# A two-layer cross-attention block: queries projected once and spread by DMA, scores in 32-row tiles, numerator and denominator in one product, division in token-major form

## Chip, cores and metric

One core of a Trainium2 chip (trn2). The metric is the device time of the whole kernel in microseconds, lower is better. The engines are PE (TensorE; PEld is its weight load), DVE (VectorE), ACT (ScalarE), POOL (GpSimd) and SP (SyncE, which here only issues DMAs).

## What is computed

Two layers over x of 4 x 512 tokens x 128, with a context of 77 tokens per batch entry, all in fp32. 16 heads of 8 columns.

```python
def attention(q, k, v, tau, delta, Wq, bq, Wk, bk, Wv, bv, Wo, bo):    # both layers
    qh = (q @ Wq.T + bq).reshape(B, L, H, E)                           # B 4, L 512, H 16, E 8
    kh, vh = ...                                                       # from the 77 context tokens
    scores = jnp.einsum('blhe,bshe->bhls', qh, kh)
    scores = scores * tau[:, None, None, :] + delta[:, None, None, :]
    a = jax.nn.softmax(scores / sqrt(E), axis=-1)
    out = jnp.einsum('bhls,bshd->blhd', a, vh).reshape(B, L, D)
    return out @ Wo.T + bo
x = x + attention(layernorm(x), ctx, ctx, ...)
x = x + low_rank_ffn(layernorm(x))        # 128 -> 32 -> 512, gelu, 512 -> 32 -> 128
x = x + attention(layernorm(x), ctx, ctx, ...)
x = x + moe(layernorm(x))                 # 8 experts of 128 -> 512 -> 128, top 2 of each token
```

## The kernel before

The work on one core falls into these stages, in order: a start (first layer norm, keys, queries and maxima of the first batch entry), four attention rounds of layer 0, the low-rank FFN between the layers together with the preparation of layer 1, four attention rounds of layer 1, the end of the routing, and the experts (40 blocks of 128 sorted rows, in a loop). A round r is one batch entry of one layer.

The softmax needs no pass over the scores for its maximum. The stacked operands `qs` and `ks` hold, along the partitions (the contraction), the high and the low half of the queries and keys as three 32-row parts (high, high, low against high, low, high; both operands are of the one-pass type fp32r), then the bias delta, and minus the maximum of each head with a row of a selector. A first product per group of 4 heads and tile of 128 tokens (`("a", c, t)`, line L1100) gives token-major scores of 4 heads x 77, whose maximum over the context DVE takes (L779) into `maxima`. These are transposed on PE (`"mt"`, L1073), copied by ACT into rows 96 to 127 of `qs` (L586), and a DMA on SP (L463) copies them to the other three groups. The second product (`scores`, L1118) then gives transposed scores (77 x 512 tokens) with the maximum already subtracted, and ACT writes their exponential to `probs` (L714).

Per round, four groups of heads each have their own projection by `wq` with columns repeated (L1087, fp32, two matrix records each), an ACT write of the high half (L580) and a DVE write of the low half (L767). `values` (L1132) forms numerator and denominator as two separate products of `probs`, with `vm` and with `ones_v`, into the two banks of `num_den`, as four matmuls side by side in 32-column tiles; ACT copies the banks (`copy_sums`, L593), DVE inverts the denominator in four quarters of 128x128 (`invert`, L789) and multiplies (`normalise`, L794), and `output` (L1152) multiplies by `wo`. `residual` (L800) adds it to x.

Each engine's program is written out by hand. A round has 16 steps of one head; beside each step stand parts of the next round (`FRONT_AT`), the finish of the round before (`finish_steps`), norms, routing (`ROUTE_AT`) and others (`BESIDE`). `BEFORE_0`, `BETWEEN` and `LATE` order the work ahead of, between and after the layers. PSUM holds a ring of 4 banks (`ring`), two banks for the scores (`sc`) and two for `num_den`. The keys of a group are spread to block-diagonal form by DVE and ACT (`spread`, L841 and L635). POOL computes the reciprocal standard deviations, fills constants at the start, adds biases to x (L553) and, at the end, issues 8 indirect DMAs for each batch entry that scatter the rows to the experts (L519), one batch entry after another, each once its places are known (`place`).

Of the kernel before, what the change touches and what calls it, by code (L numbers as in the profile page):

```python
# [14 lines left out]
ONE_ROWS, MAX_ROW = 2, 98  # L15
ROUNDS = LAYERS * BATCH
PROB_SLOTS = 10


RING = 4  # L20
NUM_STEP, DEN_STEP = 5, 7
COPY_STEPS = (4, 5)
STATS_STEP, APPLY_STEPS = 0, (7, 8, 9, 10)
FRONT_AT = {step: [("q", step)] for step in range(GROUPS)}
_tiles = [("a", c, t) for c in range(GROUPS) for t in range(TILES)]
for _step, _n in zip(range(3, 13), (1, 2, 2, 1, 2, 2, 1, 2, 2, 1)):
    FRONT_AT[_step] = FRONT_AT.get(_step, []) + [_tiles.pop(0) for _ in range(_n)]
FRONT_AT[13] = [("mt",)]


def front_at(r, step):

    return [w for w in FRONT_AT.get(step, []) if not (r % BATCH == 1 and w in (("q", 0), ("q", 1)))]


def finish_steps(r):


    return ((6, 9, 12, 13), 14, 15) if (r + 1) % BATCH else ((4, 5, 6, 7), 8, 9)

ROUTE_AT = {(6, 1): [("stats", 0)], (6, 3): [("tile 0", 0)], (6, 4): [("tile 1", 0)], (6, 5): [("tile 2", 0)],
            (6, 6): [("tile 3", 0)], (6, 15): [("transpose", 0)],
            (7, 0): [("stats", 1)], (7, 1): [("logits", 0)], (7, 2): [("exp", 0)], (7, 3): [("choose", 0), ("tile 0", 1)],
            (7, 4): [("tile 1", 1)], (7, 5): [("tile 2", 1)], (7, 6): [("count", 0), ("tile 3", 1)],
            (7, 7): [("place", 0)], (7, 8): [("transpose", 1)], (7, 9): [("logits", 1)], (7, 10): [("exp", 1), ("stats", 2)],
            (7, 11): [("choose", 1)], (7, 14): [("count", 1)], (7, 15): [("place", 1)]}
# [5 lines left out]
QUERY_DMAS, KEY_DMAS, VALUE_DMAS, FFN_DMAS, MOE_DMAS = 3, 2, 4, 6, 10  # L54

def maxima_parts(r, warm=0):

    return [item for i in range(3, 13, 2) for item in [("maxima", r, range(i, i + 2))] + [("warm", 1)] * warm]

BEFORE_0 = [("apply", 0), ("tr", 0), ("q", 0, 0), ("k", 0, 0), ("q", 0, 1), ("k", 0, 1), ("q", 0, 2), ("k", 0, 2),
            ("q", 0, 3), ("k", 0, 3), ("spread", 0, 0), ("v", 0, 0), ("stats", 1), *maxima_parts(0, warm=1),
            ("apply", 1), ("front", 0, range(13, HEADS)), ("warm", 1), ("tr", 1), ("warm", 1), ("q", 1, 0), ("q", 1, 1),
            ("spread", 0, 1), ("v", 0, 1)]  # L70
BESIDE = {(0, 13): [("spread", 0, 2), ("v", 0, 2)], (0, 14): [("tr", 2)],
# [9 lines left out]
           *maxima_parts(4)[0:1], ("fp", 3), *maxima_parts(4)[1:2], ("fq", 2), ("hidden", 3), *maxima_parts(4)[2:3], ("fo", 2),  # L81
           *maxima_parts(4)[3:4], ("fq", 3), *maxima_parts(4)[4:5], ("fo", 3), ("apply", 9), ("exp table",),
           ("front", 4, range(13, HEADS)), ("warm", 1), ("tr", 5), ("q", 5, 0), ("q", 5, 1), ("v", 1, 3), ("spread", 1, 3)]

TOKENS = BATCH * SEQ
# [1309 lines left out]
```

## Time and profile before

| | us |
|---|---|
| median of 3 runs | 412.21 |
| lowest and highest | 407.8 and 414.93 |
| profiled execution, its own time | 407.23 |
| span of that execution | 405.1 |

| engine | busy us | share |
|---|---|---|
| PE | 330.1 | 81% |
| PEld | 195.4 | 48% |
| DVE | 247.4 | 61% |
| ACT | 208.7 | 52% |
| POOL | 125.3 | 31% |

The span is the time from the first to the last instruction; the execution's own time is 2.1 us above it. Busy shares are means over stages with different limits, so the stages have to be read one by one.

### The profile page before, as it was taken

To read this page: it belongs to the slowest core of one execution; us is meant where nothing else is said; L and a number is where in the kernel's file an instruction comes from. 1 tells how busy PE (TensorE), PEld (TensorE's weight loads), DVE (VectorE), ACT (ScalarE), POOL (GpSimd) and SP (SyncE) were. 2 spreads that over 40 slices of the span, in tenths; PEclk is the share of its full clock that TensorE was granted. 3 is DMA by queue.
4 is the path that set the end of the run, shared out by engine and by line. 5 is a ranking of instruction groups with operands and counts; after the bars stand their busy time and mean duration, and the time that the engine had idled before them with its cause. 6 is when DMAs were issued, how large, how long until landed. Compare 5 with 4: busy or idle time off the path is not lost.

```text
span 405.1 us, 7106 instructions
## 1 busy us (share of the span) xinstructions
PE 330.1 (81%) x1904; PEld 195.4 (48%) x1905; DVE 247.4 (61%) x734; ACT 208.7 (52%) x488; POOL 125.3 (31%) x156
## 2 busy tenths in 40 slices
PE   7087899999989857879999997963869999999930
PEld 3044434444433243534344443332428999999930
DVE  3948574878676567856485867675703454555515
ACT  1041567767567823476676665322003676767730
POOL 3912020202022051120301012776730544544540
PEclk9668999999999889999999999796797999999985
DMA  8385100000000000000000000111221222222117
GB/s 222 116 318 252 21 0 20 2 19 2 20 3 0 0 0 2 0 19 2 19 2 19 2 19 9 52 51 39 95 66 44 73 70 63 76 65 74 48 39 306
DMA packets 14604, 22.79 MB, mean 56 GB/s; under 512 B 3563, under 2 KB 9838, under 8 KB 14286
## 3 DMA queue, kind: packets, MB, share of 16 engines
q1 hardware_dynamic: 11678, 16.35, 12.8%
q0 software_dynamic: 2336, 5.30, 4.2%
q10 hardware_dynamic: 560, 0.78, 0.7%
q8 instruction: 14, 0.23, 0.2%
q14 instruction: 16, 0.13, 0.1%
HBM read 14.78 MB, written 7.21 MB: 54 GB/s over the span
## 4 chain that ended last, share of the span: by engine, by line
PE 63%; DVE 12%; POOL 7%; issue 6%; ACT 6%; DMA 5%; SPq 1%; DVEq 0%; ACTq 0%; POOLq 0%
PE num_den L1132 14%; PE num_den L1189 10%; PE sc L1197 9%; PE sc L1118 7%; PE ring L1087 7%; POOL sorted_rows L519 6%; PE ring L1100 4%; PE ring L1073 3%; DVE xn L754 3%; PE ring L1152 2%; DVE maxima L779 2%; DMA wq<-in_wq 2%; PE sc L1215 2%; DMA probs<-results 1%; PE ring L1182 1%
## 5 line engine op out<-in xcount | busy, mean ns | idle before, releaser
L714 ACT ACTIVATE probs<-sc 77x512 f32<-77x512 f32 x128 | 73.0, 587 | 43.1 <-PE sc L1118 42.8
L688 ACT ACTIVATE probs<-num_den,e_b 128x128 f32<-128x128 f32 x160 | 45.6, 368 | 50.2 <-PE num_den L1189 50.2
L1118 PE MATMUL sc<-qs,ks 114*77 114x512 f32 x128 | 59.5, 482 | 2.9 <-ACT probs L714 2.9
L525 POOL TENSOR_SCALAR ln_var<-ln_mv 128x4 f32<-128x4 f32 x16 | 3.9, 243 | 184.9 <-DVE ln_mv L745 184.8
L779 DVE TENSOR_REDUCE maxima<-ring 128x4 f32<-128x308 f32 x128 | 52.6, 469 | 12.9 <-PE ring L1100 12.7
L564 POOL DMA_INDIRECT results<-probs,goes_to x40 | 40.0, 999 | 53.8 <-ACT probs L678 53.2
L1189 PE MATMUL num_den<-xs,hid 128*128 128x128 f32 x320 | 44.5, 284 | 0.7 <-DVE hid L984 0.7
L1197 PE MATMUL sc<-w,probs 128*128 x320 | 44.4, 282 | 0.7 <-ACT probs L688 0.7
L767 DVE SCALAR_TENSOR_TENSOR qs<-ring,bqs,qs 32x512 fp32r<-32x512 f32 x32 | 23.9, 748 | 30.4 <-ACT qs L580 29.9
L1100 PE MATMUL ring<-ks,qs 98*128 98x308 f32 x128 | 37.9, 360 | 4.5 <-DVE vm L855 2.6
L1189 PEld LDWEIGHTS num_den<-xs,hid 128*128 128x128 f32 x320 | 40.5, 199 | 1.6 <-DVE hid L984 1.0
L1118 PEld LDWEIGHTS sc<-qs,ks 114*77 114x77 f32 x128 | 18.5, 149 | 46.1 <-ACT probs L714 32.5
L1197 PEld LDWEIGHTS sc<-w,probs 128*128 128x128 f32 x320 | 39.1, 193 | 1.2 <-issue 0.9
L979 DVE COPY xs<-ring 128x128 f32<-128x128 f32 x40 | 11.7, 291 | 44.4 <-PE ring L1182 44.4
L519 POOL DMA_INDIRECT sorted_rows<-hid,slots x32 | 31.4, 981 | 20.7 <-DVE slots L940 11.9
L1132 PE MATMUL num_den<-probs,vm 128*32 128x512 f32 x256 | 34.4, 609 | 2.9 <-ACT sums L593 2.8
L1215 PE MATMUL sc<-zeros 128*128 128x512 f32 x64 | 34.8, 682 | 1.4 <-DVE zeros L1004 1.4
L1087 PE MATMUL ring<-xt,wq 128*128 128x512 f32 x64 | 34.0, 624 | 1.4 <-ACT xt L621 1.4
L1132 PE MATMUL num_den<-probs,ones_v 128*32 128x512 f32 x256 | 34.9, 618 | 0.0
L1100 PEld LDWEIGHTS ring<-ks,qs 98*128 98x128 f32 x128 | 24.1, 194 | 15.4 <-issue 5.1
L580 ACT ACTIVATE qs<-ring,bqs 96x512 fp32r<-96x512 f32 x32 | 21.8, 683 | 11.8 <-PE ring L1087 11.8
L789 DVE RECIPROCAL rden<-sums 128x128 f32<-128x128 f32 x28 | 25.0, 926 | 2.7 <-ACT sums L593 2.6
(138 smaller groups left out, 445.2 us busy)
## 6 DMA issues: line engine op xcount, KB each, us to landing
w<-in_w SPq DMA_DIRECT2D x2, 2048.0 KB
hid<-sorted_rows SPq DMA_DIRECT2D x40, 72.0 KB, 1.8
probs<-results SPq DMA_DIRECT2D x4, 512.0 KB, 4.9
qs<-qs SPq DMA_DIRECT2D x8, 192.0 KB, 2.8
x<-in_x SPq DMA_DIRECT2D x4, 256.0 KB, 4.5
out<-x SPq DMA_DIRECT2D x4, 256.0 KB, 2.4
results<-probs,goes_to POOLq DMA_INDIRECT x40, 2.3
sorted_rows<-in_pad_rows SPq DMA_DIRECT2D x1, 576.0 KB
```

The costliest lines, as they stand in the source:

```text
L519: pool.indirect_dma_start(out=sorted_rows, out_offset=bass.IndirectOffsetOnAxis(ap=to, axis=0), in_=xm[:, b % 2, t], in_offset=None).then_ ...
L564: pool.indirect_dma_start(out=results, out_offset=bass.IndirectOffsetOnAxis(ap=goes_to[:, u:u + 1], axis=0), in_=ys[:, u], in_offset=None) ...
L688: ins = nc.scalar.activation(ht[:, u % 2, i], num_den[:, u % 2, 128 * i:128 * i + 128], ACT.Relu, bias=e_b1[:, bass.ds(e[u] * FF_BLOCKS + ...
L714: nc.scalar.activation(probs[0:CTX, g % PROB_SLOTS], sc[0:CTX, g % 2], ACT.Exp).then_inc(exp_done, 1)
L779: drains(nc.vector.tensor_reduce(maxima[:, s, t, col:col + PER_GROUP], src, AX.X, ALU.max), "a", r, c, t)
L1087: fills(nc.tensor.matmul(bank("q", r, c), wq[:, l, c], xt[:, s], start=True, stop=True), "q", r, c)
L1100: fills(nc.tensor.matmul(bank("a", r, c, t)[:, 0:PER_GROUP * CTX], qs[0:98, s, c, 128 * t:128 * t + 128], ks[0:98, b, c].rearrange("p j k ...
L1118: nc.tensor.matmul(sc[0:CTX, g % 2], ks[0:STACK, b, c, j], qs[0:STACK, s, c], start=True, stop=True).then_inc(scores_ready, 1)
L1132: ins = nc.tensor.matmul(out, w, probs[:, (g + c) % PROB_SLOTS], start=(j == 0), stop=(j == PER_GROUP - 1), tile_position=(0, 32 * c))
L1189: ins = nc.tensor.matmul(num_den[:, u % 2, 128 * i:128 * i + 128], w1_own[:, u % 2, 128 * i:128 * i + 128], xs[:, u % 2], start=True, stop ...
L1197: ins = nc.tensor.matmul(sc[:, u % 2, 0:DIM], ht[:, u % 2, i], w2[:, bass.ds(e * FF + i * DIM, DIM)], start=(i == 0), stop=(i == FF_BLOCKS ...
L1215: nc.tensor.matmul(sc[:, 0], zeros[:, 0:128], zeros[:], start=True, stop=True)
```

## The change

Queries and keys are projected once for all 16 heads. ACT writes the high half `qh` and DVE the low half `ql` (each 128 x 512), and SP spreads them by three DMAs (`spread_q`) so that each group of heads has, in each of four 32-row strips (one for each head of the group), its 8 query rows as high, high, low and spare rows; keys likewise once per layer (`spread_k`). The spare rows hold delta and minus one; row 31 of each strip receives the maximum (`spread_max`, one DMA per round). The scores of a head are a product over 32 rows in the strip of that head. The maxima product keeps its size (now 128 rows) and takes block-diagonal keys `ka`, which POOL copies for each round (`keys_for`; DVE for the first). `vm` gets 16 columns of values and one of ones for each head pair, so that one product per group of heads gives numerator and denominator (`nd`, one bank, two halves per round). ACT copies a half (`evac`), PE transposes it (`nt`), DVE inverts 128x32 and multiplies 128x256 in token-major form (`norm`), PE transposes back (`bt`), ACT copies (`ot`). A round has 8 steps of two heads. PSUM is divided anew: `ring` 2 banks, `mring` 2 banks for `ON_MAX_RING`, `sc` 3, `nd` 1. `queries` slots go from 2 to 3. POOL's fills are fewer and placed apart, `probs` is no longer cleared, layer-norm applications 2 and 4 move from ACT to DVE, and the loads of the expert weights are issued after `spread_max(3)` on SP. `NORM_ORDER` and the experts' loop stay; the loop's first product uses `mring` in place of `num_den`.

```diff
-RING = 4
-NUM_STEP, DEN_STEP = 5, 7
+STEPS = HEADS // 2
+Q_SLOTS, SC_BANKS = 3, 3
+RING, MAX_RING = 2, 2
+ON_MAX_RING = ("a", "mt", "fq", "fo")
+A_NEXT = {0: range(6, 9), 1: range(9, 11), 2: range(11, 12), 3: range(12, 14), 4: range(14, 16)}
+A_AFTER_NEXT = {6: range(0, 3), 7: range(3, 6)}
-ON_VECTOR = (0, 1, 5, 6, 7, 8, 9)
+ON_VECTOR = (0, 1, 2, 4, 5, 6, 7, 8, 9)
...
+BEFORE_0 = [("k", 0), ("kh", 0), ("apply", 0), ("kl", 0), ("stats", 1), ("tr", 0), ("xt", 0), ("q", 0), ("qh", 0), ("ql", 0),
+            ("warm", 1), ("apply", 1), ("first ka",), ("warm", 1), ("tr", 1), ("xt", 1), ("q", 1), ("qh", 1), ("warm", 1),
+            *[item for i in range(0, 16, 2) for item in [*tiles_of(0, range(i, i + 2)), ("warm", 1)]],
+            ("ql", 1), ("mt", 0), ("mx", 0), ("v", 0, 0), ("stats", 2), ("apply", 2), ("tr", 2), ("xt", 2), ("warm", 1),
+            *tiles_of(1, range(6))]
+BETWEEN = [("values", 3, 3), ("evac", 3, 1), ("fp", 2), ("hidden", 0), ("nt", 3, 1), ("norm", 3, 1), ("bt", 3), ("fq", 0), ("hidden", 1),
+           ("ot", 3), ("o", 3), ("resid", 3), ("fo", 0), ("stats", 8), ("stats", 7), ("fq", 1), ("hidden", 2), ("apply", 8),
+           ("tr", 4), ("xt", 4), ("q", 4), ("qh", 4), ("ql", 4), ("fo", 1), ("apply", 7), ("ftr", 3), ("fp", 3), ("stats", 9),
+           ("fq", 2), ("hidden", 3), ("apply", 9), ("fo", 2), ("tr", 5), ("xt", 5), ("q", 5), ("qh", 5), *tiles_of(4, range(4)),
+           ("fq", 3), *tiles_of(4, range(4, 8)), ("fo", 3), *tiles_of(4, range(8, 16)), ("exp table",), ("mt", 4), ("mx", 4),
+           ("ql", 5), ("stats", 10), ("apply", 10), ("tr", 6), ("xt", 6), ("v", 1, 3), *tiles_of(5, range(6))]
+
+def round_step(r, p):
+    items = [("scores", r, 2 * p), ("scores", r, 2 * p + 1), ("exp", r, 2 * p), ("exp", r, 2 * p + 1)]
+    ...
+    if p == 5 and following:
+        items += [("mt", r + 1), ("mx", r + 1)]
+    if p in A_NEXT and following:
+        items += tiles_of(r + 1, A_NEXT[p])
+    if p == 0 and after:
+        items += [("q", r + 2)]
+    if p == 1 and b:
+        items += [("values", r - 1, 3)]
+    ...
+    if p == 2 and b:
+        items += [("evac", r - 1, 1), ("nt", r - 1, 0), ("norm", r - 1, 0)]
+    ...
...
+            def spread_q(r):
+                s = r % Q_SLOTS
+                if r >= Q_SLOTS:
+                    sp.wait_ge(scores_ready, HEADS * (r - Q_SLOTS + 1))
+                else:
+                    sp.wait_ge(qs_set[s], 1)
+                sp.wait_ge(q_high, r + 1)
+                for copy in (0, 1):
+                    sp.dma_start(qs[copy:128:4, s].bitcast(f32), qh[:].bitcast(f32)).then_inc(q_hi_rep, 16)
+                wait_drained(sp, "q", r)
+                sp.dma_start(qs[2:128:4, s].bitcast(f32), ql[:].bitcast(f32)).then_inc(q_lo_rep, 16)
+
+            def spread_max(r):
+                wait_drained(sp, "mt", r)
+                sp.dma_start(qs[MAX_AT:128:32, r % Q_SLOTS].bitcast(f32), mx[0:HEADS].bitcast(f32)).then_inc(max_rep, 16)
...
+            norm(0)
+            wait_xn(pool, 0)
+            set_queries(1)
+            norm(1)
+            set_values()
+            nc.gpsimd.memset(ka[:, 1].bitcast(f32), 0.0).then_inc(ka_set, 1)
+            keys_for(1)
...
+            def scores(r, h):
+                l, b, g, c, j = r // BATCH, r % BATCH, HEADS * r + h, h // PER_GROUP, h % PER_GROUP
+                if h == 0:
+                    pe.wait_ge(max_rep, 16 * (r + 1))
+                ...
+                if g >= SC_BANKS:
+                    pe.wait_ge(exp_done, g - SC_BANKS + 1)
+                group = slice(32 * j, 32 * j + 32)
+                nc.tensor.matmul(sc[0:CTX, g % SC_BANKS], ks[group, l, c, b * CTX:(b + 1) * CTX], qs[group, r % Q_SLOTS, c],
+                                 start=True, stop=True).then_inc(scores_ready, 1)
...
+                ins = nc.tensor.matmul(nd[32 * j:32 * j + 32], vm[0:CTX, b, c, j],
+                                       probs[0:CTX, (HEADS * r + PER_GROUP * c + j) % PROB_SLOTS],
+                                       start=(c % 2 == 0), stop=(c % 2 == 1), tile_position=(0, 32 * j))
...
+            def normalise(r, half):
+                wait_full(dve, "nt", r, half)
+                own = bank("nt", r, half).rearrange("p (g i) -> p g i", i=32)
+                ...
+                nc.vector.reciprocal(rden[:, half], own[:, :, 16:18]).then_inc(rden_done, 1)
+                ...
+                drains(nc.vector.tensor_tensor(...), "nt", r, half)
```

## Rows read from the trace of the kernel before

**Rows 1.** Busy time by stage, four stretches; columns are named in the first line.

```profile
core 0: us, PE busy (x) PEld busy (x) DVE busy (x) ACT busy (x) POOL busy (x), PEclk, DMA share, GB/s
0.00:46.40 46.40, 29.71 (x77) 15.35 (x79) 28.42 (x65) 9.42 (x17) 17.84 (x22) 0.82 0.60 202
46.40:134.80 88.40, 81.94 (x471) 34.58 (x469) 62.60 (x172) 63.09 (x122) 14.45 (x23) 1.00 0.04 8
134.80:179.00 44.20, 32.41 (x144) 18.05 (x144) 30.84 (x83) 21.85 (x35) 8.06 (x11) 0.92 0.02 5
179.00:260.90 81.90, 76.62 (x444) 33.44 (x442) 55.45 (x156) 52.01 (x103) 17.89 (x28) 0.96 0.06 15
```

**Rows 2.** Busy time in one round's length of layer 0, the same columns.

```profile
75.30:96.70 21.40, 20.90 (x122) 9.32 (x122) 17.52 (x43) 15.65 (x30) 2.94 (x5) 1.00 0.05 10
```

**Rows 3.** Groups of instructions in that round's length; the last part is idle time before them.

```profile
L714 ACT ACTIVATE probs<-sc 77x512 f32<-77x512 f32 x16 | 9.2, 588 | 5.1 <-PE sc L1118 5.0
L1118 PE MATMUL sc<-qs,ks 114*77 114x512 f32 x16 | 7.7, 485 | 0.0
L779 DVE TENSOR_REDUCE maxima<-ring 128x4 f32<-128x308 f32 x16 | 6.5, 467 | 1.3 <-PE ring L1100 1.3
...
L1132 PE MATMUL num_den<-probs,vm 128*32 128x512 f32 x32 | 4.3, 605 | 0.2 <-ACT sums L593 0.2
L1132 PE MATMUL num_den<-probs,ones_v 128*32 128x512 f32 x32 | 4.3, 605 | 0.0
L1087 PE MATMUL ring<-xt,wq 128*128 128x512 f32 x8 | 4.1, 592 | 0.0
L789 DVE RECIPROCAL rden<-sums 128x128 f32<-128x128 f32 x4 | 3.7, 934 | 0.0
...
L767 DVE SCALAR_TENSOR_TENSOR qs<-ring,bqs,qs 32x512 fp32r<-32x512 f32 x4 | 3.0, 748 | 0.7 <-ACT qs L580 0.6
L580 ACT ACTIVATE qs<-ring,bqs 96x512 fp32r<-96x512 f32 x4 | 2.7, 682 | 0.5 <-PE ring L1087 0.5
...
L1073 PE MATMUL ring<-ident,maxima 128*128 128x128 f32 x4 | 0.7, 287 | 0.3 <-DVE maxima L779 0.3
```

**Rows 4.** Timeline of PE, a numerator group and what follows; start us, us, what.

```profile
74.22 1.06 PE L1132 MATMUL num_den<-probs,vm 128*32 128x512 f32 x8 [0.15 <-ACT sums L593]
75.22 0.46 PE L1118 MATMUL sc<-qs,ks 114*77 114x512 f32 x1
75.51 0.30 PE L1100 MATMUL ring<-ks,qs 98*128 98x308 f32 x1
```

**Rows 5.** Timeline of the start: POOL's last fill, the first norm, first maxima, first scores.

```profile
13.93 6.72 DVE L754 TENSOR_SCALAR xn<-x,ln_mv,ln_rstd 128x128 f32<-128x128 f32 x4
...
16.20 4.36 POOL L511 MEMSET probs<- 64x5120 f32 x1
...
33.11 0.95 PE L1100 MATMUL ring<-ks,qs 98*128 98x308 f32 x3 [2.59 <-DVE vm L855]
...
46.44 0.71 PE L1118 MATMUL sc<-qs,ks 114*77 114x512 f32 x2
```

**Rows 6.** DMA issues: KB each and median us to landing.

```profile
qs<-qs SPq DMA_DIRECT2D x8, 192.0 KB, 2.8
```

**Rows 7.** Busy time where the granted clock falls in the last round, columns as in rows 1.

```profile
250.00:252.00 2.00, 0.92 (x7) 0.92 (x8) 0.96 (x4) 0.00 (x0) 1.28 (x1) 0.94 0.00 0
252.00:254.00 2.00, 2.00 (x12) 2.00 (x11) 0.69 (x1) 0.00 (x0) 1.40 (x3) 0.50 0.18 65
```

**Rows 8.** Timeline of PE: first maxima of round 4, first scores of rounds 4 and 7.

```profile
157.20 1.03 PE L1100 MATMUL ring<-ks,qs 98*128 98x308 f32 x3
...
175.76 0.71 PE L1118 MATMUL sc<-qs,ks 114*77 114x512 f32 x2
...
238.00 0.70 PE L1118 MATMUL sc<-qs,ks 114*77 114x512 f32 x2
```

**Rows 9.** Chain of waits, in order of time: first and last piece of the scatter.

```profile
250.72 1.33 POOL sorted_rows L519
...
297.33 2.30 DMA sorted_rows<-hid,slots
```

More of the change, by code:

```diff
@@ L31, in front_at @@
[L31 to L48, printed above, removed]
@@ new lines @@
+B2, B3, LAST = BATCH - 2, BATCH - 1, ROUNDS - 1
+LATE = [("values", LAST, 3), ("evac", LAST, 1), ("route", "place", 1), *(("route", "tile %d" % t, B2) for t in range(TILES)),
+        ("nt", LAST, 1), ("norm", LAST, 1), ("bt", LAST), ("ot", LAST), ("route", "transpose", B2), ("o", LAST), ("resid", LAST),
+        ("route", "stats", B3), ("route", "logits", B2), ("route", "exp", B2), ("warm", 2), ("route", "choose", B2),
+        ("route", "count", B2), ("route", "place", B2), *(("route", "tile %d" % t, B3) for t in range(TILES)),
+        ("route", "transpose", B3), ("route", "logits", B3), ("route", "exp", B3),
+        ("route", "choose", B3), ("route", "count", B3), ("route", "place", B3)]
@@ L344, in pixart_blocks, with use_of @@
-        uses += [u for stage, b in LATE for u in route_uses(stage, b)]
-        at = {u: i for i, u in enumerate(uses)}
+        mring_full = [sem(f"mring_full{i}") for i in range(MAX_RING)]
+        mring_drained = [sem(f"mring_drained{i}") for i in range(MAX_RING)]
+        def use_of(item):
+            kind, *which = item
+            if kind == "route":
+                name = {"transpose": "rt", "logits": "rl", "count": "rc"}.get(which[0])
+                return (name, which[1]) if name else None
+            return item if kind in ("k", "v", "q", "tr", "a", "mt", "nt", "bt", "o", "ftr", "fp", "fq", "fo") else None
@@ L609, in stage @@
                 elif kind == "apply" and which[0] not in ON_VECTOR:
-                    n, t = which
+                    n, tiles = which[0], which[1:] or range(TILES)
                     s, b = ln_slot(n), n % BATCH
@@ L1052, in _ @@
+            for item in SCHEDULE:
+                stage(*item)
             block_table()
@@ L1217, in stage @@
             def stage(kind, *which):
[L1218 to L1227 removed]
+                if kind == "scores":
+                    scores(*which)
+                elif kind == "a":
+                    maxima_of(*which)
+                elif kind == "values":
+                    values(*which)
+                elif kind == "o":
+                    output(*which)
+                elif kind == "route":
+                    route(*which)
@@ L1228, in stage @@
                 elif kind == "warm":
                     keep_warm(*which)
+                elif kind == "q":
+                    r, = which
+                    if r == 0:
+                        pe.wait_ge(query_in, 16)
+                    wait_drained(pe, "tr", r)
+                    wait_bank(pe, "q", r)
+                    fills(nc.tensor.matmul(bank("q", r), wq[:, r // BATCH], xt[:, r % 2], start=True, stop=True), "q", r)
+                elif kind == "mt":
+                    r, = which
+                    wait_drained(pe, "a", r, HEADS - 1)
+                    wait_drained(pe, "a", r, HEADS - 2)
+                    wait_bank(pe, "mt", r)
+                    for t in range(TILES):
+                        ins = nc.tensor.transpose(bank("mt", r)[0:HEADS, 128 * t:128 * t + 128], maxima[:, r % 2, t], ident[:])
+                    fills(ins, "mt", r)
+                elif kind == "nt":
+                    r, half = which
+                    pe.wait_ge(nd_copied, 2 * r + half + 1)
+                    wait_bank(pe, "nt", r, half)
+                    for t in range(TILES):
+                        part = slice(128 * t, 128 * t + 128)
+                        ins = nc.tensor.transpose(bank("nt", r, half)[:, part], nds[:, half, part], ident[:])
+                    fills(ins, "nt", r, half)
+                elif kind == "bt":
+                    r, = which
+                    wait_drained(pe, "nt", r, 0)
+                    wait_drained(pe, "nt", r, 1)
+                    wait_bank(pe, "bt", r)
+                    transposes(otok, "bt", r)
```

837 lines of the change are left out of this document (373 added, 464 removed), and 4 rows, old and new, of the table BESIDE.

## Prediction

> **What bounds the kernel now.** I read busy time by stage first, because the page's shares mix stages with different limits [rows 1]. The reader is to see that in both attention layers PE is busy for almost the whole stretch (81.9 of 88.4 us, 76.6 of 81.9) while ACT and DVE stand near 65 to 75%. In the start and between the layers no engine is full: those are chains of single steps. Next, one round's length alone [rows 2]: PE 20.9 of 21.4 us, DVE 17.5, ACT 15.7. So what PE is given per round is what a round costs, until ACT or DVE come level. Third, the groups of that round [rows 3]: they price what is removed. Then the timelines of the start [rows 5] and of the gap and the last round [rows 8], and the chain of waits at the end [rows 9]: from the first scatter at 250.7 POOL issues one indirect DMA after another to 297.3, so the 46.6 us behind the first known places belong to POOL and to no part of the attention.
>
> **Part by part: PE in a round.** Removed: three of four projections, 4.1 x 3/4 = 3.1 us, and one of two product series over `probs`, 4.3 us [rows 3]. Added: two times four transposes of the numerator and denominator and four back; four transposes cost 0.7 [rows 3], so 2.1. Maxima product, `output` and the other transposes stay. The 16 score products keep 512 columns and one record each; a product over 32 rows isn't in the trace. The nearest row is the same product over 114 rows: 0.29 us from its start to that of the next instruction [rows 4]. If two neighbours in different strips run at the same time, as the four 32-column tiles do in part (eight records of about 0.6 us each within 1.06 us [rows 3, 4]), the 16 would save up to 16 x 0.29 / 2 = 2.3 us; if each change of array shape costs about what a start behind such a group adds (0.29 against the 0.21 that 512 columns take at 2.4 GHz, so 0.1), and weights can't be loaded ahead across it (another 0.15 at 20 changes a round, estimated as half of a score's distance), they cost up to 4 more. I take nothing for both: 20.9 - 3.1 - 4.3 + 2.1 = 15.6 us, ends 13.3 and 19.6.
>
> A rule of the Trainium skill speaks against this part: "TensorEngine Tiling (Array Packing)", Key Properties, says that changing the tiling mode drains TensorE. The trace agrees in that the scores behind a group of column tiles start 1.0 us after it, not overlapped with it [rows 4]; by the rule the upper end of the two would be nearer, and by the speedup table of the same page (up to four tiles at once) the lower one.
>
> **ACT in a round.** Three of four writes of the high half go: 2.7 x 3/4 = 2.0; the copy `ot` comes, one more 512-column copy of about 0.6 (the exponential's mean [rows 3]). The two copies of sums stay as `evac`. 15.7 - 2.0 + 0.6 = 14.3, and about 1.5 less where the round has no spread of keys and no norm on ACT. **DVE**: three of four low halves (3.0 x 3/4 = 2.2) and the four quarters of the inverse (3.7) go; per half an inverse of 32 columns (0.93/4 = 0.23) and a product of 256 (half of 0.75 to all of it) come, together about 1.3: 17.5 - 2.2 - 3.7 + 1.3 = 12.9. Both are below PE's 15.6, ACT by little. **POOL** copies four blocks of 308 columns per round; its fill of 5120 columns took 4.36 us [rows 5], so 0.3 each at least and, at three times that, 1 us: 1 to 4 us per round on an engine with 18 us idle in the round [rows 2]; nothing.
>
> **Length of a round.** In each step of two heads I took the longest of PE, ACT and DVE in the written order: steps 1, 3, 5 and 7 hold a product series (1.07), steps 3 and 5 transposes too (step 3 on PE 2.4, step 5 on ACT two exponentials and two copies, 2.4), the others 1.5 to 2.0; sum 16.2 to 16.4. The maxima ring has two banks in place of four, so three maxima in a step make PE wait once for DVE; before, PE lost 0.5 a round to all waits. I take 16.3. The queue of SP: `spread_q(r + 2)` is issued in steps 2 and 3 and used from step 6, `spread_max` is issued in step 5 and used at the next step 0. With 2.8 us to landing [rows 6], for 192 KB, and perhaps 5 for three of 256 KB, both lie within two to three steps of 2 us; nothing on the path. If that cover were gone, each round would wait 1 to 2 us.
>
> Layer 0: 88.4 [rows 1] becomes 4 x 16.3 less about 1 for the first round, which has nothing to finish: 64. That is -24. Three rounds of layer 1: from 175.8 to 238.0 is 62.2 [rows 8]; three at 16.3 are 49. -13.
>
> **The start.** The first norm was applied from 13.93 to 20.65, 4.4 of it under POOL's fill of `probs` [rows 5]. That fill is gone, others wait until the norm is applied, and the scale needs `small` only. The norm ends near 8.5 to 10.5, ten to twelve us earlier. Behind it, in place of the four projections, four keys and spreads (12.5 us to the first maxima at 33.1): transpose and copy 1.7, projection 1 to 2, high and low 1.4, two or three DMA issues 1.2 to 1.8, landing 3 to 5: about 10. First maxima near 19. Then 16 maxima with 8 filler products, some of them at 1.2 GHz, 9 to 10 us (8.6 before), then in DVE's and PE's order low half, values, the third norm with POOL's two round trips, transposes, projection's copy, six maxima of the next round: 9. First scores near 38 against 46.4. -8, ends -14 and 0. The rule "SBUF — State Buffer", Who interferes with whom, of the Trainium skill (one holder of the port pair that VectorE and GpSimd share, for a whole instruction) would say the same of the removed fill; the trace agrees, with 6.72 us for four instructions of the first norm.
>
> **Between the layers.** From 134.8 [rows 1] to the first scores at 175.8 [rows 8]: 41 us. The inverse is 3 us shorter, but ACT's eight gelus stand ahead of `ot` as before they stood beside the inverse; nothing won there. One projection in place of four wins 2, the wait for the spread costs 4; the first maxima now stand behind the fourth FFN block and `q(5)`, so near 28 us into the gap against 22.4 [rows 8], but with little FFN work left among them. Behind them stands `ql(5)` on DVE, its DMA, then that of the maxima in the same queue, and six maxima of round 5 ahead of the first scores. 43 to 45 against 41: +3, ends -2 and +8.
>
> **The end.** Round 7 to the first scatter is 12.7 us (238.0 to 250.7 [rows 8, 9]). Four steps and DVE's selection give 10 to 12: -1 to -2, I take -2. Behind it the chain is POOL's, untouched. The experts are the same.
>
> Sum: -24 - 13 - 8 + 3 - 2 = -44. Span 405.1 - 44 = 361, and 2.1 us around it: 363, against 407.2 of the profiled execution, a factor of 0.89. The median of the runs shown is 5 us above that execution, so the same factor from the median gives 367; I state 363, and the difference is in the range.
>
> **Rivals.** *The scores run side by side, and ACT is the bound.* For it: column tiles overlap already. PE falls to 13.3, ACT at 13 to 14 sets rounds of 14.5. Seven and a half rounds at 1.8 less: -13, about 350. Against: only two neighbours, and full-array maxima between the pairs. Chance 0.2.
>
> *PE doesn't get the 7 us, as changes of shape and short waits take it.* Three array shapes per step, weights not loaded ahead, two-bank rings, DMAs that land late. Rounds of 18.5 to 19: +2.4 x 7.5 = 18, about 381. For it: the start behind a column group, and ACT, DVE and PE are all above 75% and wait for each other in a fixed order. Against: the old order lost only 0.5 a round. Chance 0.2.
>
> *The clock falls in the rounds; slower than before.* In the last round PE is busy 0.92 of 2 us, and the granted clock goes from 1.00 through 0.94 to 0.50, that is 1.2 GHz; with PE at 2.00 of 2.00 at that clock everything on it takes twice as long [rows 7]. If the eight rounds ran at 0.50, PE's 15.6 would be about 29 with the waits, against 21.4: +7.6 x 7.5 = +57 in place of -37, so some 455. [...] Against: between the layers PE was busy 32.4 of 44.2 us and the mean clock was still 0.92 [rows 1], and a round would have PE at 15.6 of 16.3. Chance 0.04.
>
> *It doesn't do what it says, the kernel stays near 407*: the chain of DMAs sets each round (spread of queries, maxima, scores in a row rather than two rounds ahead). Then each round costs PE's maxima and scores and two landings, 20 or more. Against: three slots of `qs`. Chance 0.04.
>
> **Chances and range.** Forecast (355 to 373) 0.52, faster rival 0.20, slower gain 0.20, no gain 0.04, slower 0.04. The range takes in both neighbours without their far tails: 344 to 387; -14 and -2 at the good ends of start and gap lie in it, as do 0 and +8. A change under 2% can't be told from none for this kernel: faster 0.93, same 0.03, slower 0.04.
>
> **What would show it.** The round's length: distance of successive `spread_max` DMAs near 16.3 (14.5 and 18.7 for the rivals). PE's busy time per round 15 to 16, `values` groups four per round at 1.07. Starts of neighbouring scores under 0.1 us apart if they overlap, 0.25 if not. First scores at 38; the gap between the layers 44; from the first scatter to the last 46.6 as before. Granted clock 1.00 in the rounds. It is wrong if ACT waits for scores more than 2 us a round, if the first maxima of a round wait for the queries' DMA, or if the gap between the layers grows by more than 8 us.

## The result, and the profile after

The changed kernel takes 452.19 us (median of 4 runs, 448.03 to 456.68) against 411.64 us of the kernel before (407.8 to 414.93): a ratio of 1.0985, 95% interval 1.0849 to 1.1122. It is slower by a tenth, where 363 us were forecast. Ratios and intervals, here and below, leave out executions in the chip's slower state (of these four, the one of 456.68 us). The profiled execution has a span of 450.1 us against 405.1.

Where the 45.0 us lie, as differences of marks in the two timelines (before: [rows 1, 5, 8, 9] and its first FFN block at 135.06; after: 45.48, 144.44, 203.76, 279.02, 343.24):

| stretch | before | after | difference | forecast |
|---|---|---|---|---|
| to the first scores | 46.4 | 45.5 | -1.0 | -8 |
| layer 0, to the first FFN block | 88.6 | 99.0 | +10.4 | -24 |
| FFN block to first scores of round 4 | 40.7 | 59.3 | +18.6 | +3 |
| rounds 4 to 6 | 62.2 | 75.3 | +13.1 | -13 |
| first scores of round 7 to the last scatter | 59.3 | 64.2 | +4.9 | -2 |
| the rest (experts) | 107.8 | 106.9 | -0.9 | 0 |

First view: busy time by stage of the changed kernel, which answers to [rows 1]; the figure behind POOL is the granted clock as a share of 2.4 GHz.

```profile
0.00:46.00 46.00, 33.02 (x85) 16.18 (x86) 28.97 (x78) 5.72 (x11) 18.59 (x31) 0.85 0.33 109
46.00:136.00 90.00, 83.71 (x326) 35.50 (x330) 39.12 (x118) 45.01 (x88) 16.72 (x28) 0.62 0.22 85
136.00:204.00 68.00, 46.20 (x174) 23.68 (x173) 28.48 (x89) 22.07 (x37) 15.27 (x24) 0.70 0.07 24
204.00:300.00 96.00, 93.07 (x334) 40.32 (x332) 36.14 (x115) 47.51 (x95) 14.23 (x24) 0.52 0.06 22
```

Before, the two attention layers stood at 1.00 and 0.96 [rows 1]; now they stand at 0.62 and 0.52, with PE busy for 93% and 97% of the stretch. DVE's and ACT's busy time fell, as the change meant it to. PE does less work in the rounds and takes longer over it. The next view, PE alone in windows of 4 us (length, busy time and records, granted clock, DMA), shows where the clock went.

```profile
32.00:36.00 4.00, 0.89 (x7) 1.00 0.46 142
36.00:40.00 4.00, 0.10 (x1) 0.67 0.33 97
40.00:44.00 4.00, 3.68 (x10) 0.50 0.00 0
44.00:48.00 4.00, 3.40 (x11) 0.97 0.02 4
48.00:52.00 4.00, 2.77 (x14) 0.88 0.14 52
52.00:56.00 4.00, 4.00 (x16) 0.50 0.39 145
...
84.00:88.00 4.00, 4.00 (x18) 0.50 0.01 4
...
112.00:116.00 4.00, 3.40 (x15) 0.50 0.00 0
116.00:120.00 4.00, 4.00 (x24) 0.59 0.30 63
120.00:124.00 4.00, 3.97 (x20) 1.00 1.01 407
```

PE waited at 33 to 40 and the clock fell to 0.50; full transposes and maxima raised it; then the rounds began, it fell again, and from 52 to 116 it stayed at 0.50 (1.2 GHz) while PE was busy 3.4 to 4.0 of each 4 us. It rose at the end of round 2, and only round 3 ran at 1.00. Layer 1 is the same from 204 to 296, without the rise. The groups of round 1 (69.1 to 97.4) answer to [rows 3]:

```profile
L689 ACT ACTIVATE probs<-sc 77x512 f32<-77x512 f32 x17 | 9.2, 589 | 20.2 <-PE sc L1122 20.2
L1110 PE MATMUL mring<-ka,qs 128*128 128x308 f32 x17 | 8.4, 566 | 1.0 <-DVE maxima L872 1.0
L1135 PE MATMUL nd<-probs,vm 77*32 77x512 f32 x32 | 7.7, 1061 | 0.0
L872 DVE TENSOR_REDUCE maxima<-mring 128x4 f32<-128x308 f32 x16 | 7.1, 477 | 16.9 <-PE mring L1110 16.9
L1122 PE MATMUL sc<-qs,ks 32*77 32x512 f32 x16 | 5.7, 704 | 0.0
```

ACT waits 20.2 us of 28.3 for scores and DVE 16.9 for maxima: PE alone sets the round. 32 value products take 7.7 us where the same number took 4.3 [rows 3]. The price of a pair of scores at both clocks is in PE's timeline, first in round 1, then in round 3:

```profile
72.75 0.71 PE L1122 MATMUL sc<-qs,ks 32*77 32x512 f32 x2
73.38 0.88 PE L1110 MATMUL mring<-ka,qs 128*128 128x308 f32 x2
74.19 1.94 PE L1135 MATMUL nd<-probs,vm 77*32 77x512 f32 x8
...
124.58 0.46 PE L1122 MATMUL sc<-qs,ks 32*77 32x512 f32 x2
...
126.72 1.07 PE L1135 MATMUL nd<-probs,vm 77*32 77x512 f32 x8 [0.50 <-issue]
```

At 1.00 two neighbours in different strips take 0.46 us, two scores of before took 0.71 [rows 5]: they do overlap. At 0.50 they take 0.71 us, what two full-speed scores took before, and the gain is gone.

### The profile page after: what moved, and what is told of

Read it like the earlier page. It is cut to its first block, busy times and chain, and to the rows that moved or that the text cites. A ratio compares the mean times of both kernels' runs of the same rounds, so it can differ in the third digit from the quotient of the medians.

```text
span 450.1 us, 6654 instructions
## 1 busy us (share of the span) xinstructions
PE 371.1 (82%) x1688; PEld 213.9 (48%) x1689; DVE 205.0 (46%) x677; ACT 184.3 (41%) x444; POOL 133.9 (30%) x180
## 4 chain that ended last, share of the span: by engine, by line
PE 70%; DVE 13%; POOL 6%; issue 4%; ACT 3%; DMA 2%; DVEq 0%; SPq 0%; POOLq 0%; ACTq 0%
PE nd L1135 12%; PE mring L1110 9%; PE mring L1183 9%; PE sc L1191 8%; PE sc L1122 8%; PE sc L1209 4%; PE ring L1100 4%; DVE maxima L872 3%; POOL sorted_rows L594 3%; PE ring L1144 3%; PE ring L1245 3%; PE ring L1230 3%; DVE xn L832 3%; PE mring L1237 1%; PE ring L1282 1%
## 5 line engine op out<-in xcount | busy, mean ns | idle before, releaser
L872 DVE TENSOR_REDUCE maxima<-mring 128x4 f32<-128x308 f32 x128 | 56.5, 476 | 78.1 <-PE mring L1110 77.0
L1110 PE MATMUL mring<-ka,qs 128*128 128x308 f32 x128 | 59.7, 538 | 8.3 <-DVE maxima L872 7.1
L791 ACT ACTIVATE probs<-mring,e_b 128x128 f32<-128x128 f32 x160 | 45.7, 368 | 50.1 <-PE mring L1183 50.1
L1135 PE MATMUL nd<-probs,vm 77*32 77x512 f32 x256 | 57.2, 983 | 1.2 <-ACT nds L715 0.6
L1110 PEld LDWEIGHTS mring<-ka,qs 128*128 128x128 f32 x128 | 31.1, 273 | 45.7 <-DVE maxima L872 22.0
L1183 PE MATMUL mring<-xs,hid 128*128 128x128 f32 x320 | 44.5, 284 | 0.5 <-DVE hid L1041 0.5
L1122 PE MATMUL sc<-qs,ks 32*77 32x512 f32 x128 | 42.5, 649 | 0.7 <-ACT probs L689 0.7
L1183 PEld LDWEIGHTS mring<-xs,hid 128*128 128x128 f32 x320 | 40.5, 199 | 1.4 <-DVE hid L1041 0.8
L1122 PEld LDWEIGHTS sc<-qs,ks 32*77 32x77 f32 x128 | 12.5, 185 | 41.1 <-issue 32.8
L1036 DVE COPY xs<-ring 128x128 f32<-128x128 f32 x40 | 11.7, 292 | 44.2 <-PE ring L1176 44.2
L1100 PE MATMUL ring<-ident,xn 128*128 128x128 f32 x48 | 10.9, 368 | 21.8 <-DVE xn L832 16.3
L1209 PEld LDWEIGHTS sc<-zeros 128*128 128x128 f32 x68 | 15.2, 236 | 15.5 <-issue 14.4
L1041 DVE COPY hid<-w 128x512 f32 x40 | 17.4, 435 | 4.3 <-PE mring L1183 2.2
```

What stands on the lines that cost most here:

```text
L791: ins = nc.scalar.activation(ht[:, u % 2, i], mring[:, u % 2, 128 * i:128 * i + 128], ACT.Relu, bias=e_b1[:, bass.ds(e[u] * FF_BLOCKS + i, ...
L872: drains(nc.vector.tensor_reduce(maxima[:, r % 2, t, c::GROUPS], src, AX.X, ALU.max), "a", r, i)
L1100: ins = nc.tensor.transpose(bank(*u)[:, 128 * t:128 * t + 128], src[:, t], ident[:])
L1110: fills(nc.tensor.matmul(bank("a", r, i)[:, 0:PER_GROUP * CTX], qs[:, r % Q_SLOTS, c, 128 * t:128 * t + 128], ka[:, r % 2, c], start=True, ...
L1122: nc.tensor.matmul(sc[0:CTX, g % SC_BANKS], ks[group, l, c, b * CTX:(b + 1) * CTX], qs[group, r % Q_SLOTS, c], start=True, stop=True).then ...
L1135: ins = nc.tensor.matmul(nd[32 * j:32 * j + 32], vm[0:CTX, b, c, j], probs[0:CTX, (HEADS * r + PER_GROUP * c + j) % PROB_SLOTS], start=(c ...
```

## The experiments

The theory formed from these rows: products that fill few of the array's 128 rows (scores over 32, values over 77; called short below, the others full) don't keep, or don't restore, the high clock, however busy they keep PE. The rivals: a PE that is busy all the time is throttled; PE's waits ahead of the rounds alone are to blame; the new order of the work costs the time, and the clock only follows.

**Each form alone.** A program of PE's products only; each kind after ten full products, then once more after PE has idled for 8.3 us.

> This kernel computes nothing of the reference: it copies x to the output and runs eight kinds of product on PE alone, each as 10 full fp32 products of 128x512 (filler), then a stretch of the kind (11 to 12 us of work at 2.4 GHz), an idle stretch of 6 to 7 us in which PE waits for DVE, and the kind again. Kinds in order: one-pass (fp32r) products over 128 rows and 77 columns; the same over 32 rows in four strips in turn; over 32 rows always in the first strip; fp32 products in four 32-column tiles over 128 rows; the same over 77 rows; fp32 transposes; one-pass products over 128 rows with 308 moving columns; fp32 projections 128x512. Theory A (the granted clock follows how much of the array's height takes part, not how long PE is busy): the strip kinds fall to 0.50 within their first stretch and stay there in the second, though PE is busy throughout; the full-height kinds stay at 1.00 and rise again after the idle stretch; 77 rows lie between. Theory B (a PE that is busy keeps its clock, and in the changed kernel something else, idle time, lowered it): all kinds hold 1.00 in the first stretch and rise in the second. Also read here: the distance of two 32-row products, 0.21 us if they follow each other and half of that or less if strips overlap.

Windows of 3 us, PE alone: four strips in turn after the idle (L205 there, from 73.2 to 77.9), then products of 32 rows from one strip (L210), then value tiles of 77 rows after the idle (L217):

```profile
75.00:78.00 3.00, 2.93 (x41) 0.77 0.00 0
...
87.00:90.00 3.00, 3.00 (x14) 1.00 0.00 0
90.00:93.00 3.00, 3.00 (x9) 0.50 0.00 0
...
120.00:123.00 3.00, 3.00 (x9) 0.50 0.00 0
...
210.00:213.00 3.00, 3.00 (x20) 0.50 0.00 0
```

The products of one strip lost the high clock with PE busy 3.00 of 3.00 us on both sides of the fall. Value tiles of 77 rows held 1.00 as long as they had it, but after the idle stayed at 0.50 for their whole second stretch (207.5 to 228.2). With everything over 128 rows (score shape, value tiles, maxima, transposes, projections) the clock rose again within the second stretch. Four strips in turn held 1.00 for their first 3.3 us. After the idle they began at 0.50 (73.2), and the clock rose while they alone ran: it stood at 0.50 up to 76.0 and at 1.00 from 76.5 to their end at 77.9. The products of these two kinds are the same 32 rows high; the difference is that four strips overlap in time and one doesn't. So the theory has to speak of the rows that are filled at the same time, and not of the height of a product. A busy PE is no protection, and two different behaviours exist: losing the clock, and not regaining it.

**One form put back at a time.** Full scores in the changed kernel (each sums over the four heads of its group, since the other strips' keys are not zeroed, so the output is another one; the number and size of the other instructions stay):

```diff
-                group = slice(32 * j, 32 * j + 32)
-                nc.tensor.matmul(sc[0:CTX, ...], ks[group, l, c, ...], qs[group, r % Q_SLOTS, c],
+                nc.tensor.matmul(sc[0:CTX, ...], ks[:, l, c, ...], qs[:, r % Q_SLOTS, c],
```

> The changed kernel with its score products over all 128 rows of the group (the four strips of a group are summed, so each head's softmax is that of the sum of four heads: the output is another one), everything else the same. Theory A1 (the 32-row scores are what lowers the clock): granted clock near 1.00 in the attention rounds, a round of 16 to 17 us, total 360 to 375. Theory A2 (the values over 77 rows, or the missing projections, are enough to hold it down): the clock stays near 0.50 in the rounds and the time within 2% of the changed kernel's 452. Theory C (changes of array shape cost the time, not the clock): a gain of some 5 to 10 us with the clock unchanged.

Full values (`probs` rows above 77 cleared once on POOL):

```diff
-  matmul(nd[32 * j:...], vm[0:CTX, b, c, j], probs[0:CTX, ...], ...)
+  matmul(nd[32 * j:...], vm[:, b, c, j], probs[:, ...], ...)
```

> The changed kernel with the value products over all 128 rows (rows 64 to 127 of probs are cleared once by GpSimd, 4.4 us beside the start), scores still over 32 rows. Theory A1 (scores lower the clock): no change, 450 to 456, clock 0.50 in the rounds. Theory A2 (the 77-row values do): clock near 1.00 in the rounds, total 360 to 375. If both count: in part, clock between, 400 to 440.

And the reverse, the kernel before with its values over 77 rows:

```diff
-  w = vm[:, b, PER_GROUP * c + j] if which == "num" else ones_v[:, j]   # probs[:, ...]
+  w = vm[0:CTX, b, PER_GROUP * c + j] if ... else ones_v[0:CTX, j]      # probs[0:CTX, ...]
```

> The kernel before with only its value products (numerator and denominator) over 77 rows in place of 128; the result is the same. Theory A2 (77 rows hold the clock down): granted clock falls in the rounds, from 1.00 to 0.5 to 0.8, time 440 or more. Theory A1 (the 32-row scores do it): clock 1.00 in the rounds, time within 1% of 411.6.

Measured: full scores 397.62 us (0.9709 of before, 0.9632 to 0.9786); full values 410.81 (0.9956, 0.9818 to 1.0094); before with short values 414.64 (1.0127, 1.005 to 1.0203). Restoring either form takes 41 to 55 us off the changed kernel's time, though it adds rows to the product and takes no work away. The mean clocks of the profiled executions are 0.869, 0.851 and 0.901, against 0.705 of the changed kernel and 0.920 of the kernel before. Short values beside scores over 114 and maxima over 98 rows cost nothing in the rounds: layer 0 takes 88.6 us there, as before, at a clock of 1.00, and rounds 4 to 6 take 62.2. What this profiled execution has above that of before, 7.2 us, is 5.8 us in POOL's scatter (52.4 against 46.6 us from its first piece to its last), which the edit doesn't touch. So the large loss takes both short forms together.

**All products full, the keys masked.** The keys of the scores come from `ka`, where the other heads' strips are zero; it gets a third slot and its row 31. The values take 128 rows, as above.

```diff
+  matmul(sc[0:CTX, ...], ka[:, r % 3, c, CTX * j:CTX * j + CTX], qs[:, r % Q_SLOTS, c], ...)
-  group = slice(32 * j, 32 * j + MAX_AT)      # what is copied into ka
+  group = slice(32 * j, 32 * j + 32)
```

> The changed kernel with every product of a round over all 128 rows again: the scores take their keys from ka, where the other three heads of a group are zero (a third slot of ka, its row 31 copied too), and the values take 128 rows of vm and probs. Theory (the clock falls because the 32-row scores and the 77-row values fill too little of TensorE's rows): with both gone the granted clock of the stages is .90 or more, rounds take about 17 us (before 18.3 to 21.7, changed kernel 23 to 28), and the time is 375 to 388. Rival 1 (each of the two costs only a part and the rest of the loss lies in the new order of the work or in the copies): one of them alone gave 398 and 411, both together stay at 395 or above, at a clock of .85 to .87. Rival 2 (the restored clock exposes ScalarE's exps as the bound): rounds of 16 us at clock 1.00, with PE idle between pairs, 370 to 380.

396.99 us, 0.9696 of before (0.9626 to 0.9766), clock 0.866. The theory's 375 to 388 was too low, and the first rival's words ("stay at 395 or above, at a clock of .85 to .87") fit the numbers: full values add nothing once the scores are full (0.9709 and 0.9696), while full scores take 2.6% off, some 11 us, once the values are full (0.9956 to 0.9696), so short scores cost about that much by themselves. The rounds are what the theory said: the first exponentials of rounds 1 to 3 come 17.9 and 17.5 us apart, those of rounds 5 to 7 17.5 and 16.5. What kept the time up is elsewhere: from the first FFN block to the scores of round 4 it takes 59.7 us, as the changed kernel does (59.3), against 40.7 before. So the new order of the work between the layers costs about 19 us, with the lower clock that goes with its waits (0.73 in this stretch, in e5 as in the changed kernel, against 0.92 before); short products have no part in it.

**More work on PE.** The changed kernel with each maxima product issued twice.

```diff
+  nc.tensor.matmul(bank("a", r, i)[...], qs[...], ka[:, r % 2, c], start=True, stop=True)
   fills(nc.tensor.matmul(bank("a", r, i)[...], qs[...], ka[:, r % 2, c], ...), "a", r, i)
```

> The changed kernel with each of its 128 full-height maxima products issued twice into the same bank: 128 products of work that nothing needs, .22 us each at 1.00 and .44 at .50, or 28 us and 56 us of PE in all. Theory (the clock follows how many of the array's rows and columns the products fill): the added full-height work lifts the granted clock above the changed kernel's .705, to .80 or more, and the time is below its 452, some 410 to 440. Rival 1 (a PE that is busy all the time is throttled for that): the clock stays at .70 or falls, and the time rises by the added work, to 480 to 500. Rival 2 (the scores and values alone decide, whatever stands between them): clock as it was, the same 480 to 500.

427.41 us (423.41 to 434.41), clock 0.816. With 128 products more, PE's busy time in the profiled execution falls from 371.1 to 344.3 us and the kernel is 25 us faster than the changed one. Both rivals of that run expected 480 us or more; they fall.

**Mixtures.** PE's products alone again, mixed as a round mixes them; the idle is 8.3 us here too.

> Products alone, no other engine in their way: six mixtures, each run as 10 groups after ten full products at 1.00, then again as 8 groups after an idle of about 6.6 us. A group is what a round of the kernel issues for four heads: two scores, two maxima products, two scores, two maxima, four values. Mixture 1 is the changed kernel's (32-row scores, 77-row values), 2 has full scores, 3 full values, 4 both, 5 the changed kernel's with four maxima for two, 6 the changed kernel's without maxima. Theory of the filled rows: 1 and 6 fall to .50 and stay there after the idle, 4 holds 1.00 and rises from .50, and 2, 3 and 5 lie between (they hold longer or rise where 1 does not). Rival (a single product's form decides, the worst in the mixture): every mixture with a 32-row score falls, 1, 3, 5 and 6, and only 2 and 4 hold. Rival (it is a question of PE's idle time in the kernel alone): all six hold 1.00 while PE is busy.

Windows of 4 us, PE alone: the changed kernel's mixture warm and after the idle, full scores after the idle, full values after the idle, the doubled maxima warm and after the idle.

```profile
40.00:44.00 4.00, 4.00 (x25) 1.00 0.00 0
48.00:52.00 4.00, 0.00 (x0) 0.61 0.00 0
56.00:60.00 4.00, 4.00 (x16) 0.50 0.00 0
84.00:88.00 4.00, 4.00 (x15) 0.50 0.00 0
...
140.00:144.00 4.00, 4.00 (x27) 0.87 0.00 0
144.00:148.00 4.00, 4.00 (x29) 1.00 0.00 0
...
208.00:212.00 4.00, 4.00 (x24) 0.84 0.00 0
212.00:216.00 4.00, 4.00 (x26) 1.00 0.01 4
...
320.00:324.00 4.00, 4.00 (x30) 1.00 0.01 4
...
388.00:392.00 4.00, 4.00 (x17) 0.50 0.00 0
```

This is the main finding in one view. The changed kernel's mixture kept 1.00 for its whole first stretch (to 45.5), and after the idle it ran its whole second stretch, from 54 to 92, at 0.50 with PE full. With full scores, or full values, or both, the clock was back at 1.00 within 8 us of the restart. The theory's detail was partly wrong: mixtures 1 and 6 don't fall by themselves, they only fail to rise; 3 rises like 2 and 4; and 5, the doubled maxima, did not rise in this test, though in the kernel the same doubling gave back part of the clock.

**The order, with full and with short products.** The starts of both layers reordered: the first scores no longer stand behind the third norm and six maxima of the next round; the maxima of round 4 no longer behind the last FFN blocks, which fill the wait for the spread; POOL's fills go ahead of the norm that they disturbed, and the DMA of the first maxima goes ahead of a load of x.

```diff
-  ("stats", 2), ("apply", 2), ("tr", 2), ("xt", 2), ("warm", 1), *tiles_of(1, range(6))]
+  ("stats", 2), ("warm", 3)]        # the rest moved into steps 0 to 2 of round 0
-  ... ("q", 5), ("qh", 5), *tiles_of(4, range(4)), ("fq", 3), *tiles_of(4, range(4, 8)), ("fo", 3), ...
+  ... ("stats", 9), *tiles_of(4, range(4)), ("fq", 2), ("hidden", 3), ... ("mt", 4), ("mx", 4),
+  ("ql", 5), ("apply", 10), ("tr", 6), ("xt", 6), ("fq", 3), ("v", 1, 3), ("fo", 3)]
```

> The kernel of e5 (all products of a round over 128 rows) with the order around the two starts changed: the first scores no longer stand behind the third norm's transposes and the second round's first maxima, the maxima of round 4 start as soon as its queries are spread, and not behind the last FFN blocks, which now fill the wait for the spread of the maxima. From e5's trace: first exps at 46.3 go to about 37 (maxima transposed at 31.1, spread by 35.5), and the exps of round 4 at 182.1 go to about 165 (queries spread at 149, 16 maxima and their drains 9 us, FFN blocks between, spread 3 us). Theory (those waits lie on the path, and shorter waits also cost less clock): 397 - 9 - 15 = 373, at a clock of .88 or more. Rival (the work moved into the rounds lengthens them by what the starts gain, by 2 to 3 us each on DVE and ScalarE): 385 to 392.

> e7 with one thing put back: scores over 32 rows and values over 77, as in the changed kernel, the order of e7 kept. Theory (products that fill few rows hold a high clock but do not raise it again, so that each wait of PE is followed by a long stretch at .50): windows of 4 us at .50 with PE busy all the time, in rounds 0 to 2 or in layer 1, a clock of .75 or less, and the time 30 to 60 us above e7's. Rival 1 (the waits at the two starts alone threw the clock, and a smoother order keeps it): clock as in e7, and the time within 5 us of it or below it, since neighbouring scores of different strips overlap (.71 us for two at .50). Rival 2: only layer 1 falls, 15 to 25 us above e7.

e7: 389.86 us, 0.9514 of before (0.9409 to 0.962), clock 0.873. e8, which differs from it in the short scores and values alone: 447.63 us, 1.0926 (1.0764 to 1.1088), clock 0.712. This is the cleanest pair: 58 us for the two short forms, in the same order of work. The page of e8 shows it in PE's busy tenths and the granted clock, 40 slices of the span:

```profile
PE   8697989999988656688999999968376999999950
PEclk9897555555795885876555555566679799999995
```

The same two lines of e7:

```profile
PE   8598869889975758598897986775959999999930
PEclk9879899998999655878999999565979999999985
```

In e8 the 5s stand under PE's 8s and 9s, in both layers. In e7 PE shows 6s to 9s there, with the clock mostly at 8 and 9. e7's own gain over e5 is 7 us where 24 were expected: the first exponentials came at 36.2 (expected 37) but round 0 grew to 23.3 us with the work moved into it, and round 4 began at 170.5 and not 165. Its rival (385 to 392) was right.

**PE's waits filled.** e7 with 18 products of zeros (its expectation counts 19) ahead of waits that PE has anyway:

```diff
+  HOT = {("tr", 4): 2, ("ftr", 3): 2, ("o", 3): 2, ("bt", 7): 1, ("rc", 1): 3, ("rc", 3): 3, ...}
+  def hot(*u):
+      for _ in range(HOT.get(u, 0)):
+          nc.tensor.matmul(bank(*u), zeros[:, 0:128], zeros[:], start=True, stop=True)
   # each wait on data now stands behind wait_bank and hot
```

> e7 with 19 products that nothing needs (zeros times zeros, 128 rows, fp32, .94 us each at 1.00 and 1.9 at .50 in e7's rows of L1215), put where PE waits in e7: ahead of the transposes of round 4's norm and of the last FFN norm, of the output of round 3, and in the routing between the last round and the expert blocks. Theory (PE's waits cost their clock a few microseconds later as well, and full products in them keep it): windows of the stage 124:156 above e7's .50 to .58, and the time 3 to 8 us below e7's 390. Rival (the clock falls all the same, and a filler started at .50 stands in the way of the product that it waits for): 2 to 8 us above e7.

382.45 us (379.49 to 388.65), 0.9317 of before (0.9202 to 0.9433), clock 0.936: 7 us below e7, though the two were not timed side by side (their ratios to the kernel before overlap a little). The stage between the layers in e7, columns as in the first view above:

```profile
124.00:170.00 46.00, 32.73 (x117) 19.25 (x118) 21.53 (x72) 13.31 (x24) 12.94 (x21) 0.63 0.10 36
```

And in e9:

```profile
124.00:170.00 46.00, 34.37 (x133) 19.05 (x131) 25.34 (x83) 16.32 (x29) 12.97 (x21) 0.81 0.10 35
```

Its four runs lie below all seven of the kernel before (407.08 to 414.93), so it beats both kernels; that the fillers made it faster than e7 rests on the smaller gap between those two.

## Why the prediction was wrong

**The step that failed** is the clock of the rounds. The 16.3 us of a round are added up from rows at 1.00 ("Granted clock 1.00 in the rounds"), and the rival "the clock falls in the rounds" got 0.04; measured were 0.62 and 0.52 in the two layers, and rounds of 23.0 to 28.3 us. The rival was tied to a PE that is busy for only part of the time; in the changed kernel PE is busy 93 to 97% of the stretches at low clock. I had excluded it by "a round would have PE at 15.6 of 16.3", and by the gap of before, where PE was busy 32.4 of 44.2 us at 0.92 [rows 1]. Both arguments take busy time as what the clock follows. But the products of a round before filled 98, 114 or 128 of the array's rows [rows 3, 4]; that trace held no stretch of products that fill few rows, so it could not carry the argument. The change took the 16 scores of a round from 114 rows to 32 and 32 value products from 128 to 77; that was the unknown, and nothing in the sum stood for it. "TensorE: Matmul & The Clock Gate" of the Trainium skill, What's actually happening, says that the gate is set by how busy PE has been; windows such as 52:56 and 84:88 above, PE at 4.00 of 4.00 and the clock at 0.50, show that busy time by the profile isn't the measure, and here the measurement decides.

That the rival's "some 455" lies so near the 452 measured is in good part luck. It had all eight rounds at some 29 us and put +57 us on them. Only rounds 1 and 5 came near that (28.3 each), and the attention stretches of the table add +10.4 and +13.1; +18.6 come from between the layers, where the rival had +3, and +4.9 from the end, where it had -2.

**PE in a round: 15.6 us, ends 13.3 and 19.6.** With the clock back the size is right. In round 5 of e5, from its first exponential to that of round 6, PE is busy 15.50 us of 17.50:

```profile
199.30:216.80 17.50, 15.50 (x91) 8.20 (x90) 9.36 (x22) 11.47 (x22) 0.00 (x0) 1.00 0.13 48
```

The question whether neighbouring strips overlap, where I took nothing, has its answer in the 0.46 us above: 0.25 us less for a pair, 2.0 for the eight pairs of a round, near the end that I had given as up to 2.3. The same page, Why this matters for your kernels, says that small products in different row strips run at the same time, and the trace agrees; what it saves is lost at the lower clock, where a pair takes 0.71. ACT (11.47) and DVE (9.36) were forecast at 14.3 and 12.9 for the fullest round; both stayed clear of PE, as forecast. What a change of array shape costs, the other term taken as nothing, was not measured by itself. The term that was too small is PE's waits: 0.7 us in the forecast round of 16.3, 2.0 here, 1.4 of it for DVE to empty the two banks of the maxima, a wait that the prediction had named. In e5 rounds take 16.5 to 17.9 us once they run, and the first of each layer 20.4 and 17.2.

**Layer 0 and rounds 4 to 6: -24 and -13.** Measured +10.4 and +13.1. In e5, which keeps the changed kernel's order and fills the rows, layer 0 takes 76.1 us (12.5 less than before) and rounds 4 to 6 51.1 (11.1 less). So the short products cost 23 us in the one and 24 in the other, and of the -37 forecast about -24 was there to be had.

**The start: -8.** Measured -1. The first half was right: the norm ended at 8.2 (forecast 8.5 to 10.5), taking 1.12 us with no fill beside it, and the first maxima came at 20.65 (forecast 19). The second half, "9" us from the last maxima to the first scores, took 14: the third norm waits for POOL and then takes 3.44 us on DVE beside POOL's fill of `qs`, and PE's queue holds the scores behind its transposes.

```profile
32.71 0.59 ACT L709 ACTIVATE mx<-mring 16x512 fp32r<-16x512 f32 x1 [12.05 <-PE mring L1237]
...
34.03 0.60 SPq L490 DMA_DIRECT2D qs<-mx  x1
...
36.31 1.80 POOL L570 MEMSET qs<- 128x2048 f32 x1
36.41 3.44 DVE L832 TENSOR_SCALAR xn<-x,ln_mv,ln_rstd 128x128 f32<-128x128 f32 x4 [1.97 <-POOL ln_rstd L608]
...
39.90 1.12 PE L1100 MATMUL ring<-ident,xn 128*128 128x128 f32 x4 [7.01 <-DVE xn L832]
...
45.48 0.45 PE L1122 MATMUL sc<-qs,ks 32*77 32x512 f32 x2
```

The scores needed only the DMA issued at 34.03; in e7, with the queue reordered, they start at 35.7. I had removed one fill of POOL from beside the first norm and not looked for the others beside the later ones.

**Between the layers: +3, ends -2 and +8.** Measured +18.6, outside its ends, and 19.0 in e5, so it is not the short products. Two terms were mis-sized: the first maxima of round 4 came 37 us into the gap (144.44 to 181.78) where I had 28, and from them to the scores it took 22 where I had 16. `ot` of round 3 behind ACT's gelus (154.91) holds up the output, the residual and so the norm; behind the last maxima stand `ql(5)`, a norm on ACT, its transposes and six maxima of round 5. I had named these and priced them too low, and the sum took no lower clock in this stretch (0.73 against 0.92). e7 and e9 bring the stretch to 54.3 and 51.3 us; some 10 us above the 40.7 of before remain, and which step holds them wasn't tested.

**The end: -2, the experts: 0.** +4.9 and -0.9; e5 has -1.7 and -1.1. Of the +4.9, 0.9 lie ahead of the first scatter (13.6 us against 12.7; in e5, with full products, 10.9, as forecast) and 4.0 in the scatter itself: 50.6 us from its first piece to its last, where the prediction has 46.6 as before. It took 46.8 in e5 and 52.4 in the kernel before with short values, with none of its instructions changed; why it varies stays open. The experts' 0 was right.

## What to carry to other kernels

Before making a product smaller, ask what it does to TensorE's clock and not only to its time at full speed: a kernel that lives at 2.4 GHz can fall to 1.2 GHz with PE shown as full. Read PE's busy share always beside the granted clock; a 9 over a 5 is lost time. Zeros in the unused rows cost the value groups nothing (1.07 us over 77 rows, 1.06 over 128, both at 1.00), and a pair of scores the overlap of its strips (0.72 us in e5 against 0.46). In these kernels that 0.25 us was far less than the clock was worth, so a masked full-height product is the safer form, and where PE must wait, a product that nothing needs can pay for itself.

## What the runs showed of the hardware

- Short products behave by history: the mixture of 32-row scores, full maxima and 77-row values held 1.00 from 1.00 and stayed at 0.50 from 0.50, in the same program, for 38 us of full PE behind an idle of 8.3 us.
- Adding 128 full products to the kernel took 25 us off its time and 27 us off PE's busy time.
- 32-row products from one strip lost the clock with PE full (1.00 up to 90.0, 0.50 from there); the same products from four strips in turn raised it from 0.50 to 1.00 (0.50 up to 76.0, 1.00 from 76.5).
- At 1.00, products from four row strips in turn took 0.06 us each (3.25 us for 52), full-height ones of the same output 0.24 (12.6 us for 52), and two neighbours in different strips 0.46 for the pair with full products around them.
- What the chip measures (rows filled at the same time, or something that goes with them, such as the data that moves in the array) stays open: the runs changed the number of rows, and with it the zeros. Zero strips in the keys did as well as filled ones (clock 0.866 in e5, 0.869 with full scores over filled strips), and fillers of zeros times zeros went with a clock of 0.936 where it was 0.873 without them.
